# First stage of a two-layer graph network kernel: messages first in two buffers, keys and values behind, edge-group list built during the gather

## The edit

The rows x are loaded first, then the message, key and value weights, then the edge lists. Layer 0's loop over chunks is written out: messages of a chunk are computed right after its transpose, in two buffers (Hs and a part of the ring), and the transposed rows in three. Keys and values are two products of 256 columns instead of one of 512, in their own PSUM region, placed behind the messages; GpSimd adds relu and exp of the keys for chunks 0 to 2, VectorE for 3 and 4. The mask after the four rounds is one instruction instead of two. The list of pairs is computed after the last chunk's messages, and the gather of groups 0, 1 to 2, 3 to 4 and from 5 on waits only for what still occupies those parts of the ring. The column of ones of the ring is set by GpSimd group by group, and the conversion of dst is on GpSimd. `borders`, `steps`, `columns` and `words` hold the unchanged instructions of the list, with other PSUM addresses and other places in the ring.

```diff
+        xTs = [xT[:]] + [ring[:, k * SLOT:k * SLOT + KD * CN].rearrange("p (k n) -> p k n", k=KD) for k in (5, 6)]
...
+        Hs2 = [Hs[:], ring[:, 0:CT * D].rearrange("p (j f) -> p j f", f=D)]
...
-            for d, s in first:
-                sp.dma_start(d, s).then_inc(S["lists_in"], 16)
-            sp.wait_ge(S["start_set"], 1)
             for c in range(NC):
                 last = c == NC - 1
                 n = CT - 1 if last else CT
-                if c == 1:
-                    for d, s in early:
-                        sp.dma_start(d, s).then_inc(S["early_in"], 16)
+                if last:
+                    sp.wait_ge(S["start_set"], 1)
                 sp.dma_start(X[:, c * CT:c * CT + n, :], a["x"][c * CN:c * CN + n * P, :].rearrange("(j p) f -> p j f", p=P)).then_inc(x_in[c], 16)
+                if c == 0:
+                    sp.dma_start(wn[:], a["wn"]).then_inc(S["wn_in"], 16)
             sp.dma_start(X[0:TAIL, NT - 1, :], a["x"][(NT - 1) * P:N, :]).then_inc(x_in[NC - 1], 16)
+            for d, s in early:
+                sp.dma_start(d, s).then_inc(S["early_in"], 16)
+            for d, s in first:
+                sp.dma_start(d, s).then_inc(S["lists_in"], 16)
...
+                def keep(c):
+                    sp.wait_ge(S["a_xT_written"], c + 1)
+                    sp.dma_start(xnT_d[:, :, c * CN:(c + 1) * CN], xTs[c % 3]).then_inc(S["a_xT_stored"], 16)
+
+                def offer(c):
+                    sp.wait_ge(S["a_messages_final"], c + 1)
+                    sp.dma_start(table[0][c * CN:(c + 1) * CN, :].rearrange("(j p) f -> p j f", p=P), Hs2[c % 2]).then_inc(table_put[c % 2], 16)
+
+                def clear(c):
+                    for z in slots:
+                        z = z.rearrange("(p r) f -> p (r f)", p=P)
+                        w = z.shape[1] // (NC - 1)
+                        sp.dma_start(z[:, c * w:(c + 1) * w], acc[:, 0:w]).then_inc(S["zeroed"], 16)
+
+                if L == 0:
+                    keep(0)
+                    clear(0)
+                    keep(1)
+                    clear(1)
+                    offer(0)
+                    clear(2)
+                    keep(2)
+                    keep(3)
+                    offer(1)
+                    clear(3)
+                    keep(4)
+                    offer(2)
+                    offer(3)
+                    offer(4)
+                    sp.wait_ge(S["a_xT_stored"], 16 * NC + 16)
+                    sp.wait_ge(S["a_kv_in_psum"], NC - 1)
+                    sp.dma_start(xT[:], xnT_d[:, :, 0:CN]).then_inc(S["b_xT_loaded"], 16)
...
+            gp.wait_ge(S["lists_in"], 16 * len(first))
+            gp.wait_ge(S["start_set"], 3)
+            gp.tensor_copy(dst[:, 0:ET], oh[:].rearrange("p j n -> p (j n)")[:, 0:ET].bitcast(I32)).then_inc(S["dst_ready"], 1)
             gp.wait_ge(S["loaded"], 16 * len(loads))
-            gp.wait_ge(S["pairs_listed"], -(-MAXN // 512) + 1)
+            for q in range(2):
+                gp.tensor_copy(Vb[:, :, q, P], valid[:, 0:CT]).then_inc(S["valid_placed"], 1)
+            for c in range(NC - 2):
+                gp.wait_ge(S["a_k_read"], c + 1)
+                gp.wait_ge(S["a_exp_done"], c + 1)
+                gp.tensor_tensor(Kb[:], Kb[:], ex[:], ALU.add).then_inc(S["a_keys_written"], 1)
 
             for L in range(2):
-                gp.wait_ge(S["a_table_stored"], 16 * NC * (L + 1) + 16)
+                if L == 0:
+                    gp.wait_ge(table_put[0], 48)
+                    gp.wait_ge(table_put[1], 32)
...
+                    elif L == 0:
+                        if g == 1:
+                            gp.wait_ge(S["pairs_prepared"], 1)
+                        if g == 3:
+                            gp.wait_ge(S["pairs_listed"], -(-MAXN // 512) + 1)
+                        if g == 5:
+                            gp.wait_ge(S["a_kv_in_psum"], NC)
+                            gp.wait_ge(S["a_xT_stored"], 16 * NC + 16)
+                        gp.memset(ring4[:, g, :, D:AP_], 1.0).then_inc(S["ring_ones"], 1)
...
+                    def message_out(c):
+                        if c >= 2:
+                            ac.wait_ge(table_put[c % 2], 16 * (c // 2))
+                        ac.wait_ge(S["a_messages_in_psum"], c + 1)
+                        ac.activation(Hs2[c % 2], ps[:, MSG:MSG + CT * D].rearrange("p (j f) -> p j f", f=D), ACT.Copy).then_inc(S["a_messages_in_sbuf"], 1)
+
+                    k0 = ps[:, R2:R2 + CT * D].rearrange("p (j f) -> p j f", f=D)
+
+                    def key_out(c):
+                        ac.wait_ge(S["a_k_in_psum"], c + 1)
+                        ch.link(ac.activation(tmp[:], k0, ACT.Relu, scale=-1.0))
+                        ac.activation(Kb[:], k0, ACT.Relu).then_inc(S["a_k_read"], 1)
+                        ch.join()
+                        ac.activation(ex[:], tmp[:], ACT.Exp, scale=-1.0).then_inc(S["a_exp_done"], 1)
+
+                    def value_out(c):
+                        ac.wait_ge(S["a_kv_in_psum"], c + 1)
+                        for j in range(CT):
+                            i = ac.activation(Vb[:, j, :, 0:P], k0[:, j, :].rearrange("p (a f) -> p a f", a=2), ACT.Copy, scale=valid[:, c * CT + j:c * CT + j + 1])
+                        i.then_inc(S["a_values_written"], 1)
+
+                    ac.activation(warm[:, 4:5], eps[:], ACT.Sqrt)
+                    root(0, 0)
+                    root(0, 1)
+                    x_turned(0)
+                    for c in range(2, NC):
+                        root(0, c)
+                    ac.activation(warm[:, 0:1], eps[:], ACT.Exp)
+                    message_out(0)
+                    rows_ready(1)
+                    x_turned(1)
+                    rows_ready(2)
+                    message_out(1)
+                    ac.wait_ge(S["loaded"], 16 * len(loads))
+                    key_out(0)
+                    x_turned(2)
+                    rows_ready(3)
+                    value_out(0)
+                    message_out(2)
+                    x_turned(3)
+                    rows_ready(4)
+                    key_out(1)
+                    message_out(3)
+                    value_out(1)
+                    x_turned(4)
+                    key_out(2)
+                    message_out(4)
+                    value_out(2)
+                    for c in range(3, NC):
+                        key_out(c)
+                        value_out(c)
...
+            v.wait_ge(S["start_set"], 2)
+            whole_rows(0)
+            v.memset(KV[:], 0.0).then_inc(S["a_kv_cleared"], 1)
...
-            do(v.memset(ring4[:, :, :, D:AP_], 1.0))
...
+                def outer_added(c):
+                    v.wait_ge(S["a_ktv_in_psum"], c + 1)
+                    v.tensor_tensor(KV[:], KV[:], kv0_ps, ALU.add).then_inc(S["a_ktv_added"], 1)
+
+                def keys_final(c):
+                    v.wait_ge(S["a_k_read"], c + 1)
+                    v.wait_ge(S["a_exp_done"], c + 1)
+                    v.tensor_tensor(Kb[:], Kb[:], ex[:], ALU.add).then_inc(S["a_keys_written"], 1)
+
+                def best(c, between):
+
+                    H = Hs2[c % 2]
+                    v.wait_ge(S["a_messages_in_sbuf"], c + 1)
                     for r in range(4):
                         for j in range(CT):
-                            i = v.max(m8[:, j, :], (Hs if r == 0 else Wk)[:, j, :])
+                            i = v.max(m8[:, j, :], (H if r == 0 else Wk)[:, j, :])
                         do(i)
                         for j in range(CT):
-                            i = v.match_replace(Wk[:, j, :], m8[:, j, :], (Hs if r == 0 else Wk)[:, j, :], SENT)
+                            i = v.match_replace(Wk[:, j, :], m8[:, j, :], (H if r == 0 else Wk)[:, j, :], SENT)
                         do(i)
-                        if r == 0:
-                            keys_values(c)
-                    do(v.tensor_tensor(flat(Wk), flat(Wk), flat(Hs), ALU.not_equal))
-                    v.tensor_tensor(flat(Hs), flat(Wk), flat(Hs), ALU.mult).then_inc(S["a_messages_final"], 1)
-                    if not more:
-                        heads()
-
-                def keys_values(c):
-                    held("a_ktv_in_psum", v5(L, c))
-                    v.tensor_tensor(KV[:], KV[:], kv_ps, ALU.add).then_inc(S["a_ktv_added"], 1)
-                    v.wait_ge(S["a_ktv_added"], v5(L, c) + 1)
-                    v.sem_inc(S["idle_v"], 1)
+                        if r in between:
+                            outer_added(between[r])
+                    v.scalar_tensor_tensor(H, Wk[:], SENT, H, ALU.is_equal, ALU.mult).then_inc(S["a_messages_final"], 1)
 
                 n0 = 0
                 if L == 0:
-                    with v.Fori(0, NC - 1) as c:
-                        ch.loop(c, 11)
-                        messages(c, True)
-                    ch.end(NC - 1)
-                    messages(NC - 1, False)
```

(236 more changed lines are left out.)

78 lines of the change are left out of this document (30 added, 48 removed).

## The computation

```python
def layer0_front(x, src, dst):                      # N, E = 3125, 50000; D = 256
    xn = layernorm(x)
    # graph part: top 32 of 256 features of every row, summed over incoming edges
    h_neigh = xn @ W_neigh
    _, idx = jax.lax.top_k(h_neigh, 32)
    h_sparse = h_neigh * zeros_like(h_neigh).at[rows, idx].set(1.0)
    summed = segment_sum(h_sparse[src], dst)
    neigh = summed / maximum(deg, 1.0)[:, None]
    h_self = xn @ W_self
    # attention part: 8 heads of 32
    q, k, v = split(xn @ Wqkv.T, 3)
    k = elu(k) + 1.0
    kv = einsum('nshd,nshm->nhmd', k, v)
    ksum = sum(k, axis=1)
    ...
```

## Where the time went without the edit

| | before |
|---|---|
| median of 3 runs | 1946.13 us (1943.26 to 1949.96) |
| profiled execution | 1947.12 us, span 1945.3 us |
| granted TensorE clock, mean | 0.834 of full |
| TensorE busy | 1376.7 us (71%) |
| VectorE busy | 751.2 us (39%) |
| ScalarE busy | 361.5 us (19%) |
| GpSimd busy | 909.8 us (47%) |
| gathers of message rows, both layers | 784, busy 791.5 us |
| mean DMA rate | 107 GB/s |

### Its profile

One profiled execution on the slowest core, in us unless ns is written; L12 is line 12 of the kernel. 1 busy time (PEld: TensorE's weight loads), 2 busy tenths in 40 slices (PEclk: granted clock), 3 DMA queues, 4 the chain that ended last, 5 costly groups with the idle time before them and its releaser, 6 DMA issues.

```text
span 1945.3 us, 23066 instructions
## 1 busy us (share of the span) xinstructions
PE 1376.7 (71%) x5594; PEld 1045.2 (54%) x5595; DVE 751.2 (39%) x1683; ACT 361.5 (19%) x560; POOL 909.8 (47%) x900
## 2 busy tenths in 40 slices
PE   4874777798787757078147886877898835999970
PEld 1543566676675646067135565666686722666640
DVE  5887353444543246312421125555643330000006
ACT  2122122221210005023232110001000511121113
POOL 2001777777777730500557777777775022000015
PEclk9887888998899785578568888888898856999995
DMA  6242333333343310188434443333332022233213
GB/s 214 86 173 90 100 111 97 109 113 99 95 128 100 103 49 1 66 248 260 130 116 129 119 128 117 111 113 113 100 98 78 1 71 96 79 113 106 86 34 121
DMA packets 106568, 209.05 MB, mean 107 GB/s; under 512 B 18273, under 2 KB 68735, under 8 KB 105500
## 3 DMA queue, kind: packets, MB, share of 16 engines
q0 software_dynamic: 42432, 115.47, 20.4%
q1 hardware_dynamic: 64092, 93.10, 14.3%
HBM read 163.21 MB, written 45.74 MB: 107 GB/s over the span
## 4 chain that ended last, share of the span: by engine, by line
PE 33%; POOL 28%; issue 14%; DVE 12%; DMA 4%; ACT 3%; SPq 2%; POOLq 2%; DVEq 1%; ACTq 0%
POOL ring L448 23%; PE ps L1151 8%; PE ps L1351 6%; PE ps L1340 5%; PE ps L1103 3%; DVE Wk L832 2%; POOL slots L468 2%; DVE m L829 2%; PE ps L1285 2%; POOL acc L477 1%; POOL ring L477 1%; PE ps L1097 1%; PE ps L1265 1%; PE ps L1133 1%; POOLq L439 1%
## 5 line engine op out<-in xcount | busy, mean ns | idle before, releaser
L448 POOL DMA_INDIRECT ring<-table,src x784 | 791.5, 1010 | 422.5 <-issue 249.8
L1151 PE MATMUL ps<-ring,oh 128*128 x2336 | 593.8, 416 | 170.3 <-POOLq L455 84.6
L1151 PEld LDWEIGHTS ps<-ring,oh 128*128 128x128 f32 x2336 | 482.8, 210 | 276.1 <-issue 194.1
L780 DVE TENSOR_TENSOR oh<-iota,dst 128x512 f32 x292 | 198.3, 693 | 466.9 <-PE ps L1151 375.1
L477 POOL DMA_INDIRECT acc<-yslots,gidx x25 | 29.9, 1197 | 274.6 <-DMA yslots<-Wk 267.3
L468 POOL DMA_INDIRECT slots<-acc,sidx x50 | 50.3, 1005 | 198.9 <-DVEq L1055 95.9
L1351 PE MATMUL ps<-ring,acc 128*128 128x256 f32 (+1 forms) x512 | 118.9, 386 | 0.0
L1072 DVE COPY Wk<-ps 128x768 f32<-128x768 f32 x8 | 7.7, 958 | 286.5 <-PE ps L1351 286.5
L1340 PE MATMUL ps<-xT,ring 128*128 128x489 f32 x256 | 109.2, 586 | 1.5 <-ACT xT L651 1.5
L1103 PE MATMUL ps<-wqkv,xT 128*128 128x512 f32 x200 | 98.0, 650 | 13.9 <-DVE KV L843 12.4
L1351 PEld LDWEIGHTS ps<-ring,acc 128*128 128x128 f32 (+1 forms) x512 | 92.3, 185 | 24.3 <-issue 10.8
(11 more groups left out here) (257 smaller groups left out, 1565.9 us busy)
## 6 DMA issues: line engine op xcount, KB each, us to landing
ring<-w_dram SPq DMA_DIRECT2D x16, 1024.0 KB
ring<-table,src POOLq DMA_INDIRECT x784, 2.8
slots<-acc SPq DMA_DIRECT2D x4, 1792.0 KB, 7.6
xnT_d<-xT SPq DMA_DIRECT2D x10, 640.0 KB, 3.9
xT<-xnT_d SPq DMA_DIRECT2D x10, 640.0 KB, 4.5
ring<-ew_dram SPq DMA_DIRECT2D x32, 192.5 KB, 2.8
acc<-ew_dram SPq DMA_DIRECT2D x24, 192.5 KB, 3.0
slots<-acc SPq DMA_DIRECT2D x4, 1024.0 KB, 9.3
```

What stands on the lines that cost most here:

```text
L448: gp.indirect_dma_start(ring4[:, g % R, j, 0:D], None, table[L], bass.IndirectOffsetOnAxis(ap=src[:, t:t + 1], axis=0)).then_inc(slot_in[g ...
L780: v.tensor_tensor(oh[:, GH * h:GH * (h + 1), :], iota[:, bass.ds(w128, P)].unsqueeze(1).to_broadcast([P, GH, P]), dst[:, bass.ds(g4 + GH * ...
L1151: i = mm(ps[:, bass.ds(((n + n0) % 2) * B + 6 * B, AP_)], oh[:, j, :], ring[:, bass.ds((g % R) * (GT * AP_) + j * AP_, AP_)], start=j == 0 ...
```

## A guess before measuring

GpSimd's gather issue was taken to bound layer 0's stage, with VectorE the chain before it. The first gather 62 us earlier and 2 us of stalls gave 1946 - 62 + 2 = 1886 us, range 1872 to 1910.

## Timing with the edit

Faster: a run takes 3.1% less time than it did.

The changed kernel takes 1886.8 us (median of four, 1882.41 to 1889.8), the kernel before 1946.29: ratio 0.9692, 95% interval 0.9663 to 0.972, so about 60 us less. The profiled execution took 1889.39 us, span 1887.6, mean granted clock 0.842.

What follows compares the result with a forecast made beforehand.

Steps and rivals of the forecast that it cites:

- GpSimd's issue bounds the stage: Layer 0's 392 gathers: the stage lasts as long as GpSimd issues, about 520 us, and its end moves with its start.
- the prediction's sum: Whole kernel: 1946 us, less 62 for the earlier first gather, plus 2 for stalls, gives 1886 us.
- two sources: Before the first gather: lists no longer ahead of the rows, and chunks at about 18 us instead of 25.4.
- The sum up to the first gather: Start of layer 0: first message at 23 us, five chunks to 113, slips 1 to 2, store 5; gather near 120.
- The conversion of dst: Kernel start: VectorE waits for the lists and converts dst, 6.09 us, counted in the chain before the first gather.
- 30 us of VectorE work could go behind the last chunk: Borders, pair list, last keys and heads run under the first gathers; seven ring groups hold 74 us, so GpSimd shouldn't stall.
- The 2 us of stalls: Layer 0's gather stage: a few us of stalls likely because TensorE is fuller, entered in the sum as 2 us.
- The prediction's estimate for TensorE: Layer 0's gather stage: about 425 us of TensorE work must now fit into 485.
- The strongest rival: Gather stage: VectorE and gathers slow each other, or TensorE lags; at 1.50 us per gather 68 more, 1954; slower 0.03.

## Review

### Why the prediction was right

**Main cause.** The kernel is 60 us faster because GpSimd issues its first gather 61.0 us earlier (121.6 us instead of 182.6), and the stage behind it moves along at its old length: the 392 gathers took 519.5 us from first to last, 519.1 before. With the first gather held back by 32.5 us by one wait, and nothing else edited, the last came 28.7 us later and the kernel took 1912.96 us, 29 us more. The opposite view, that the fuller TensorE sets the stage, would have left under 10 us of it.

**That GpSimd's issue bounds the stage** was read from its gathers running to one pace with 0.3 us of waits for TensorE. It held, and was the step that carried the prediction's sum.

**Where the 61 us come from.** The prediction had two sources: the lists and the conversion of dst no longer ahead of the rows, and a shorter pace per chunk. Top-k started 28.1 us earlier, and from there to the first gather it is 32.9 us less. With the list of pairs put back in front the first gather came 20.3 us later (1903.58 us for the kernel); with a single message buffer 16.1 us later (1903.84 us); with the mask in two passes 5.6 us later (1892.06 us). Together that is 42 of the 61, if the three add up, which no run shows. The other 19 were not undone one by one. Some 8 lie ahead of the top-k, which began at 49.2 us with the list put back in front and at 57.5 before the change. The rest lies behind its start, and the likely places are the keys and the next rows, which stood inside VectorE's chunk; that is argued, not shown.

**The sum up to the first gather came out partly by luck.** It had the first message in SBUF at 23 us, and it was there at 29.3. The first chunk's normalization took 5.44 us for 1.7. Then TensorE had the messages ready at 23.9 us, but ScalarE copied them only from 28.1 on, because its roots for the statistics of all five chunks stand ahead of the copy. Against these 6.3 us, five chunks took 88.6 us (29.4 to 118.0), 3.1 us of waiting ahead of the last included, where 90 and 1 to 2 of slips were allowed, and store and release took 3.6 us where 5 were. So the first gather was forecast at 120 and came at 121.6.

**The conversion of dst was misread.** Its 6.09 us on VectorE were taken as the price of an instruction that the change removes. On GpSimd the same conversion took 0.51 us. On VectorE it ran from 6.80 to 12.88 us, and a memset of GpSimd from 7.01 to 12.67; in the changed kernel the first chunk's normalization meets that memset, and the first of its five instructions takes 4.16 us instead of 0.41. The rows of the changed kernel:

```profile
7.02 5.66 POOL L455 MEMSET acc<- 128x6682 f32 x1
8.67 5.44 DVE L820 TENSOR_SCALAR XN<-X,rs,nm 128x256 f32<-128x256 f32 x5
22.87 0.51 POOL L458 CAST dst<-oh 128x392 f32<-128x392 int32 x1 [10.20 <-DMA ring<-dnext_dram]
```

The wait changed victims: of the 6 us some 3.7 came back. With the list of pairs put back in front, the normalization began at 32.3 us, behind the memset, and none of the five took over 0.412 us. There a small integer tensor_scalar of the list met the memset instead and took 2.32 us (10.38 to 12.70), where it took 0.16 in the changed kernel.

**That 30 us of VectorE work could go behind the last chunk with hardly a stall** held. TensorE's first sum was 12.3 us behind the first gather before and is 46.0 us behind it now (167.7 and 121.6), and GpSimd waited 0.9 us for it in all. It waited 1.5 us more ahead of the fourth group of gathers, for the list of pairs, which is now closed only at 155 us:

```profile
L498 POOL MEMSET ring<- 128x8 f32 x7 | 0.9, 125 | 21.2 <-DMA table<-Hs 19.7 <-DVEq L885 1.5
```

The 2 us of stalls that the prediction allowed are of that size, though it expected them from TensorE. With another 11 us of delay ahead of the sums and the attention, made of VectorE instructions that read one operand from PSUM, TensorE's first sum came 10.1 us later still and the kernel took 1886.4 us, no change. So there was still room for 10 us in the seven groups of about 10.6 us. The prediction's estimate for TensorE, 425 us of work in 485, was too full: from its first sum to the last gather it was busy 389.5 of 473.4 us, where it was busy 400.2 of 506.8 before (mean granted clock 0.91 and 0.88).

**The strongest rival** was that gathers and VectorE slow each other, or that the fuller TensorE falls behind the ring. The first is real in kind and small in size. It needed 1.50 us per gather, and the pace stayed at 1.33. VectorE's busy time beside the gathers grew from 214.8 to 232.8 us, and yet gathers of over 1.05 us were 76 of 392 (28.6 us over the usual 0.946 in all), where they were 81 (30.1 us). With eight more VectorE instructions of 128x1280 beside them, all on SBUF, they were 91 (36.2 us), and the last gather came 6.4 us later, though only 3.0 us of that lie in the eight gathers that met them. The second did not come: GpSimd's waits for TensorE were 0.3 us before and are 0.9 us now.

### What to carry to other kernels

Where one engine's issue rate sets a long stage, time saved ahead of its first instruction is worth nearly its full length, and time saved on another engine is worth nothing as long as the buffer in between takes up that engine's lag. So move everything that the first item doesn't need behind it, and look at what reaches the start (here the lists, a store between chunks and one mask pass) before tuning the stage. How much lag the buffer still takes can be measured by a delay put in on purpose. Such a delay can have costs of its own: here eight VectorE instructions on SBUF slowed the gathers that they met by 3.0 us, and nine with an operand in PSUM slowed none.

### What the runs showed of the hardware

An indirect DMA on GpSimd, one gather of 128 rows, took 0.95 us alone. Beside eight VectorE tensor_tensor instructions in a row, with both operands and the result in SBUF, seven gathers took 1.22 us and one 2.00. Beside nine in a row with one operand in PSUM, all ten took 0.95. Over the stage of the changed kernel none of some 117 gathers that met no VectorE instruction took over 1.05 us. Among tensor_tensor instructions of 128x1280 on SBUF operands alone, all 18 gathers that met one of two forms did (10 with Hs and lng, 8 with X and Vb), but of the other 24 that met an instruction of this kind only 12 did. Of the 38 that met one of this size with a PSUM operand 1 did. So such an instruction can slow a gather but does not always, and what decides it was not found.

The other direction is dearer. While a GpSimd memset of 5.66 us ran, a VectorE tensor_scalar from SBUF to SBUF took 4.16 us instead of 0.41, a conversion of 392 columns 6.08 us where GpSimd does it in 0.51, and a tensor_scalar of 49x3 integers 2.32 us instead of 0.16. All three ended 0.02 to 0.22 us behind the memset. Three tensor_reduce instructions beside the same memset took 1.20 us each, as they did without it.

The Trainium skill, page "SBUF — State Buffer", section "Who interferes with whom", says that the two engines share a pair of SBUF ports, which goes as a lock for a whole instruction to whichever issues first when VectorE's copy, cast or tensor_scalar runs in a two-port mode. The 4.16 and 2.32 us beside the memset agree with that. So do the 6.08: that conversion began 0.2 us ahead of the memset, but while another instruction of GpSimd, an iota from 3.42 to 7.06 us, still ran. Which mode the VectorE instructions ran in no trace shows. It also says that a tensor_tensor with both inputs in SBUF contends with GpSimd's reads of SBUF, and infers that it does not hold up the writing of DMA descriptors. Here eight of them in a row added 0.27 us to each of seven gathers. The gathers also read their row numbers from SBUF, so this may be the first of the two, and no run here tells them apart.
